# Levels, gate, expert mixing and last MLP as one block on one core

### Which function is being tuned?

```python
# part 1, 2: long convolution, channel mix (not touched)
# part 3: linear attention, then three levels
x = x + linear_attention(layernorm(x))
h = layernorm(x)
for l in range(3):
    h = gelu(h @ cms_w1[l] + cms_b1[l]) @ cms_w2[l] + cms_b2[l]     # 256 -> 1024 -> 256
x = x + h
# part 4: one gate per batch, mixed expert weights, one MLP per batch
h = relu(x @ gate_w1.T + gate_b1)
g = (h @ gate_w2.T + gate_b2).mean(axis=1)                          # 8 batches x 8 experts
mW1 = W1 + einsum('be,efh->bfh', g, TW1)                            # 1024 x 256 per batch
mb1 = b1 + g @ Tb1
mW2 = W2 + einsum('be,ehf->bhf', g, TW2)
mb2 = b2 + g @ Tb2
out = gelu(x @ mW1[b].T + mb1[b]) @ mW2[b].T + mb2[b]
```

### What was edited?

The levels, the gate, the mixing and the last MLP are one stage with all loops written out. The gate of a block runs among the levels of the next pair (blocks 14 and 15: among the first blocks of the last MLP). Four teams of two batches each get logits, biases and mixing of their own; two chunks are mixed at a visit, 21 visits among the levels and 11 in the first seven blocks of the last MLP. The expert weights are read once for each team. One mixing product is now 128 rows by 32 columns (2 batches of 16 rows) over 512, four of them fill the four partition groups of a bank, and the base weights are added at the eviction. The turned block of the gate is stored to memory and read back as the input of the last MLP. A batch's raw weights are laid into the place of the weights of a level that is done. Low halves share their buffer with the whole value.

```diff
+TEAM = 2
+TEAMS = BATCH // TEAM
+SLICES = P // (TEAM * GROUP)          # 4
+CUT = SHARE * D // SLICES             # 512
 class Hidden:
-        self.g = [ph.sb(f"g{n}", [P, BLK]) for n in range(RING)]
-        self.gp = [ph.pair(f"gp{n}", [P, BLK]) for n in range(RING)]
+        for n in range(RING):
+            lo, g = ph.twins(f"gp_lo{n}", [P, BLK])
+            self.g.append(g[:, :])
+            self.gp.append((ph.sb(f"gp_hi{n}", [P, BLK], F32R), lo))
...
     def gelu(self, act, n, f, bias):
-        wait(act, self.lo_done, n - RING + 1)
+        wait(act, self.used, n - RING + 1)
...
+        ODD = {(0, 0): 3, (0, 1): 2, (1, 1): 4, (2, 0): 1, (2, 1): 3}
+        EVEN = {(0, 0): 3, (0, 1): 2, (2, 0): 1}
+        PLACES = [(p, l, b, f) for p in range(3, BATCH) for (l, b), f in (ODD if p % 2 else EVEN).items()]
+        LATE = [(i, 8) for i in range(3)] + [(i, f) for i in range(3, 7) for f in (2, 7)]
...
+            def load_chunks(v):                       # sync
+                for c in (2 * v, 2 * v + 1):
+                    wait(sp, mw_mm, c - 1)
+                    wait(sp, mw_ev, c - 1)
+                    k = c % CHUNKS
+                    sp.dma_start(tw[c % 2][:, :, :].rearrange("p s n -> p (s n)"),
+                                 tw_d[k * P:(k + 1) * P, :]).then_inc(tw_loaded[c % 2], 16)
+                    sp.dma_start(base[c % 2][:, :], base_d[k * P:(k + 1) * P, :]).then_inc(tw_loaded[c % 2], 16)
...
+            for i in range(NBLK):                     # sync, last MLP
+                j = NBLK + i
...
+                if i + 1 < NBLK:
+                    load_hT(i + 1)
+                if i % 2 == 0 and i // 2 + 1 < BATCH:
+                    load_w(i // 2 + 1)
+                late(i, 2)
...
+                    store(out_dram, j - 1)
+                load_res(y_dram, j)
+                late(i, 7)
+                late(i, 8)
...
+            def keep_chunks(v):                       # vector
+                for n, c in enumerate((2 * v, 2 * v + 1)):
+                    dve.wait_ge(mw_mm, c + 1)
+                    wait(dve, mw_stored[n], 16 * v)
+                    dve.tensor_tensor(mw[n][:, :], pT[n][:, :], base[n][:, :], ALU.add).then_inc(mw_ev, 1)
...
+            def gate_turn(j):                         # tensor
+                banks_free(g_taken, j + 1)
+                pe.wait_ge(gate.done, j + 1)
+                for h in range(DH):
+                    for t in range(TT):
+                        last = pe.transpose(pT[h][:, t * P:(t + 1) * P], xg_tokens[:, t, h * P:(h + 1) * P],
+                                            consts["ident"][:, :])
+                last.then_inc(g_turned, 1)
+            def gate_product(j):
+                banks_free(g_summed, j + 1)
+                for m in range(DH):
+                    for k in range(DH):
+                        mm = pe.matmul(pT[m][:, :], gw1[:, k, m * P:(m + 1) * P], xg_T[:, k, :], start=k == 0,
+                                       stop=k == DH - 1)
+                mm.then_inc(g_mm, 1)
+            def spread(t):
+                pe.matmul(pT[0][:, 0:TEAM], esel[:, :], g, start=True, stop=True)
+                for f in range(FT):
+                    pe.matmul(pT[0][:, TEAM * (f + 1):TEAM * (f + 2)], tb1[:, f * P:(f + 1) * P], g, start=True,
+                              stop=True)
+                for b in range(TEAM):
+                    to = pT[1][:, b * D:(b + 1) * D]
+                    pe.matmul(to, gB[:, b, :], tb2[:, :], start=True, stop=False)
+                    mm = pe.matmul(to, ones[0:1, :], eb2[:, :], start=False, stop=True)
+            def mix_chunks(v):
+                banks_free(mw_ev, 2 * v + 2)
+                team = 2 * v // CHUNKS
+                pe.wait_ge(mix_done, 2 * team + 2)
+                for n, c in enumerate((2 * v, 2 * v + 1)):
+                    pe.wait_ge(tw_loaded[n], 32 * (v + 1))
+                    for s in range(SLICES):
+                        rows = P // SLICES
+                        mm = pe.matmul(pT[n][s * rows:(s + 1) * rows, :], mix[team % 2][:, :, :].rearrange("p b r -> p (b r)"),
+                                       tw[n][:, s, :], start=True, stop=True)
+                    mm.then_inc(mw_mm, 1)
...
+                        v = visit(p, l, b, f)          # tensor, in each pass over the tiles of a level
+                        if v is not None:
+                            mix_chunks(v)
```

More of the change, by code:

```diff
@@ L1263, in gelu_levels @@
                       (b2[:, :, :].rearrange("p a b -> p (a b)"), b2_d),
-                      (b2row[:, :], b2row_d.unsqueeze(0).broadcast_to([P, D]))], split)
-        front = Front(ph, n_dram, consts["ident"])
[L1266 to L1270, removed]
-        hid = Hidden(ph)
+                      (b2row[:, :], b2row_d.unsqueeze(0).broadcast_to([P, D])),
@@ new lines, in levels_and_experts @@
+        hp, hf = [], []
+        for b in range(2):
+            lo, x = ph.twins(f"hp_lo{b}", [P, DH, BLK])
+            hp.append((ph.sb(f"hp_hi{b}", [P, DH, BLK], F32R), lo))
+            hf.append(x[:, :, :])
+        hid = Hidden(ph)
+        gate = TokenNorm(ph, "gate")
+        xg = ph.sb("xg", [P, TT * D])
+        hsum = ph.sb("hsum", [P, DH, NBLK])
+        hm = ph.sb("hm", [P, DH, TEAM])
+        gT = ph.sb("gT", [EXPERTS, BATCH])
+        gP = ph.sb("gP", [P, TEAM])
+        gB = ph.sb("gB", [EXPERTS, TEAM, P])
@@ L1303, in _ @@
-            for b in range(2):
[L1304 to L1320, removed]
@@ new lines, in _ @@
+            for b in range(2):
+                load_front(0, b)
+            load_res(x_dram, 0)
+            for p in range(BATCH):
+                mixing(visit(p, 0, 0, 3))
+                if p:
+                    store(y_dram, 2 * p - 1)
+                    load_res(x_dram, 2 * p)
+                    store_hT(2 * p - 2)
+                if p + 1 < BATCH:
+                    load_front(p + 1, 0)
+                mixing(visit(p, 0, 1, 2))
+                if p + 1 < BATCH:
+                    load_front(p + 1, 1)
+                if p:
+                    store_hT(2 * p - 1)
+                mixing(visit(p, 1, 1, 4))
+                if p == BATCH - 1:
+                    load_w(0)
+                mixing(visit(p, 2, 0, 1))
+                if p == BATCH - 1:
+                    load_hT(0)
+                mixing(visit(p, 2, 1, 3))
+                store(y_dram, 2 * p)
+                load_res(x_dram, 2 * p + 1)
+                if p == 2:
+                    load_chunks(0)
@@ L1326, in _, with finish @@
+            store(out_dram, 2 * NBLK - 1)
+            for s in back.stored:
+                sp.wait_ge(s, 16 * NBLK)
         @block.gpsimd
         def _(pool):
[L1328 to L1333, removed]
+            def finish(j):
+                back.rstd(pool, consts, j // 2, j % 2)
+                pool.wait_ge(back.zn_done, j + 1)
+                pool.wait_ge(res_loaded, 16 * (j + 1))
+                z = back.z[j % 2]
+                pool.tensor_tensor(z[:, :, :], z[:, :, :], xres[:, :, :], ALU.add).then_inc(back.added, 1)
@@ L1335, in _, with move @@
+            def move(p, b):
+                j = 2 * p + b
+                pool.wait_ge(front.loaded[b], 16 * (p + 1))
+                back.z_free(pool, p, b)
+                wait(pool, gate.done, j - 1)
+                pool.wait_ge(front.xn_done, j + 1)
+                pool.tensor_tensor(back.z[b][:, :, :], front.x[b][:, :, :],
+                                   b2row[:, :].unsqueeze(1).broadcast_to([P, TT, D]), ALU.add).then_inc(moved, 1)
             for b in range(2):
                 front.rstd(pool, consts, 0, b)
[L1338 to L1348, removed]
+            for p in range(BATCH):
+                if p:
+                    finish(2 * p - 1)
+                move(p, 0)
+                if p:
+                    gate.factors(pool, consts, p - 1, 1)
+                move(p, 1)
+                if p + 1 < BATCH:
@@ L1349, in body @@
                     for b in range(2):
                         front.rstd(pool, consts, p + 1, b)
-                finish(p, 0)
-            passes(pool, body)
-            finish(PAIRSOF - 1, 1)
+                finish(2 * p)
+                gate.factors(pool, consts, p, 0)
+            finish(NBLK - 1)
+            gate.factors(pool, consts, BATCH - 1, 1)
+            for i in range(NBLK):
+                finish(NBLK + i)
         @block.scalar
@@ L1379, in high @@
[L1379 to L1387, removed]
+                act.wait_ge(hf_done[b], 3 * p + l + 1)
+                act.activation(hp[b][0][:, :, :], hf[b], ACT.Identity).then_inc(hhi_done[b], 1)
@@ new lines, in high_late, with gate_apply, gate_take @@
+            def high_late(i):
+                act.wait_ge(hT_loaded[i % 2], 16 * (i // 2 + 1))
+                act.activation(hp[i % 2][0][:, :, :], hf[i % 2], ACT.Identity).then_inc(hhi_done[i % 2], 1)
+            def gate_apply(p, b):
+                j = 2 * p + b
```

(186 more changed lines are left out.)

742 lines of the change are left out of this document (252 added, 490 removed).

### What did one profiled run look like?

The page is one execution under the profiler, slowest core; times in us unless marked ns, Lnnn a source line. Parts: engine busy times, 40 slices in busy tenths (PEclk is TensorE's granted clock), DMA queues, the critical chain, the costliest instruction groups (busy, mean ns, idle before and its releaser), DMA issues. The chain is left out here.

```text
span 3271.3 us, 46567 instructions
## 1 busy us (share of the span) xinstructions
PE 2840.5 (87%) x16210; PEld 2191.8 (67%) x16210; DVE 1820.9 (56%) x3589; ACT 1458.6 (45%) x2386; POOL 868.4 (27%) x663
## 2 busy tenths in 40 slices
PE   3588888877958999949999999999999587699998
PEld 1255555555746777737888888888888444488887
DVE  3588989866745666653434444344443331366665
ACT  1333343415634444425555555555555361254554
POOL 0055566655851112100101011010110110033332
PEclk9799999988989999979999999999999799899999
DMA  1111111013430111030101001010000128613220
GB/s 44 36 39 39 39 39 38 26 56 99 135 112 27 39 38 38 32 125 13 33 7 39 9 29 32 6 38 11 28 26 1 57 65 276 237 58 97 81 74 27
DMA packets 148501, 183.93 MB, mean 56 GB/s; under 512 B 7747, under 2 KB 141973, under 8 KB 143264
## 3 DMA queue, kind: packets, MB, share of 16 engines
q1 hardware_dynamic: 148384, 182.45, 17.1%
HBM read 123.71 MB, written 58.72 MB: 56 GB/s over the span
## 5 line engine op out<-in xcount | busy, mean ns | idle before, releaser
L1213 DVE TENSOR_TENSOR gl_gp_lo<-gl_g,gl_gp_hi 128x512 fp32r<-128x512 f32 x384 | 283.7, 740 | 578.1 <-ACT gl_gp_hi L1207 314.6
L1200 ACT ACTIVATE gl_g<-gl_pg,gl_b 128x512 f32<-128x512 f32 x384 | 262.2, 683 | 338.2 <-PE gl_pg L91 336.2
L89 PE MATMUL gl_pg<-gl_hp_hi,gl_w_lo 128*128 128x512 f32 x768 | 305.7, 398 | 0.0
L90 PE MATMUL gl_pg<-gl_hp_lo,gl_w_hi 128*128 128x512 f32 x768 | 304.4, 396 | 0.0
L91 PE MATMUL gl_pg<-gl_hp_hi,gl_w_hi 128*128 128x512 f32 x768 | 304.2, 396 | 0.0
L1207 ACT ACTIVATE gl_gp_hi<-gl_g 128x512 fp32r<-128x512 f32 x384 | 242.9, 633 | 12.2
L2312 POOL TENSOR_TENSOR hy_pm<-hy_pm 128x1024 f32<-128x1024 f32 x64 | 166.7, 2605 | 173.7 <-DVE hy_pm L2469 173.7
L943 DVE TENSOR_TENSOR la_sT<-la_pS,la_causal 128x512 f32<-128x512 f32 x256 | 158.5, 681 | 81.7 <-PE la_pS L1061 81.7
L89 PE MATMUL gl_pH<-gl_gp_hi,gl_w_lo 128*128 128x512 f32 x512 | 202.6, 396 | 0.2 <-DVE gl_gp_lo L1213 0.2
L91 PE MATMUL gl_pH<-gl_gp_hi,gl_w_hi 128*128 128x512 f32 x512 | 202.5, 396 | 0.0
L90 PE MATMUL gl_pH<-gl_gp_lo,gl_w_hi 128*128 128x512 f32 x512 | 202.5, 396 | 0.0
(11 more groups left out here) (306 smaller groups left out, 6977.6 us busy)
## 6 DMA issues: line engine op xcount, KB each, us to landing
g_tw<-expert_rows_dram SPq DMA_DIRECT2D x16, 1024.0 KB, 5.6
batch_weights<-g_mw SPq DMA_DIRECT2D x16, 1024.0 KB, 9.4
bm_raw<-batch_weights SPq DMA_DIRECT2D x16, 1024.0 KB, 7.3
hy_x<-u_dram SPq DMA_DIRECT2D x16, 512.0 KB, 3.6
hy_x<-u_dram SPq DMA_DIRECT2D x8, 1024.0 KB, 5.3
x_after<-hy_zy SPq DMA_DIRECT2D x8, 1024.0 KB, 4.3
cm_x<-x_after SPq DMA_DIRECT2D x16, 512.0 KB, 4.2
cm_x_res<-x_after SPq DMA_DIRECT2D x16, 512.0 KB, 5.6
```

The source lines that it names most:

```text
L89: pe.matmul(out, w_lo, x_hi, start=start, stop=False)
L90: pe.matmul(out, w_hi, x_lo, start=False, stop=False)
L1200: act.activation(self.g[s][:, :], self.pg[s][:, :], ACT.Gelu_apprx_tanh, bias=bias).then_inc(self.g_done, 1)
L1213: dve.tensor_tensor(self.gp[s][1][:, :], self.g[s][:, :], self.gp[s][0][:, :].bitcast(F32), ALU.subtract).then_inc(self.lo_done, 1)
```

### What were the times without the change?

| | |
|---|---|
| median of 3 runs | 3277.87 us (3272.19 to 3278.03) |
| the profiled execution's own time | 3273.08 us |
| its span in the profile | 3271.3 us |
| PE busy | 2840.5 us, 87% |
| DVE busy | 1820.9 us, 56% |
| ACT busy | 1458.6 us, 45% |
| POOL busy | 868.4 us, 27% |
| DMA | 183.93 MB, 56 GB/s over the span |
| granted clock, mean | 0.947 |

### Faster or slower?

The edit saved 4.6% of the run time.

The changed kernel takes 3125.12 us (median of 4 runs, 3122.54 to 3129.45), the kernel before 3276.72 us on the same chip (4 runs): a ratio of 0.9541, 95% interval 0.9524 to 0.9558. The profiled execution's span went from 3271.3 to 3120.8 us, 150.5 us less.

What follows compares the result with a forecast made beforehand. TensorE was taken to bound the kernel on both sides of the changed stages. 316 us off and 165 us back gave 151 us less, about 3127 us; with 8 us allowed for waits, 3135 us, range 3112 to 3168.

Steps and rivals of the forecast that it cites:

- The interval between the stages, 278 us, goes as a whole: Between the levels and the last MLP: 278 us with only gate, mixing, three starts and loads vanish as a separate stage.
- The turns of x in the last MLP, 14 us, go: Last MLP: 15 or 16 turns of x drop, 0.93 us each, 14 us, since turned x returns from memory.
- Of 25.0 us of waits for low halves 20 go: Last MLP: 20 of TensorE's 25.0 us of waits go, since VectorE loses its norms and the front's start.
- 4 us of slow clock: Last MLP: removing the slow start of TensorE's clock there gives about 4 us.
- Mixing costs 65 us: Mixing inside the stream: 64 chunks cost TensorE 65 us, priced by attention records starting 1.01 us before the next work.
- The gate costs 72 us: Gate inside the stream: each block takes 0.93 + 3.6 = 4.5 us of TensorE, 72 us for 16.
- the biases 28 us: Teams' biases inside the stream: the 2.6 us series repeats, plus about 4.5 us for rows, 28 us for four teams.
- Late waits for loads, 8 us: Last MLP's early blocks: mixing visits meet weight loads, x loads and stores in one queue; 8 us of waits allowed.
- the sum: Whole kernel: 316 us off and 165 us of TensorE work back, net 151 us less, about 3127 us.
- the allowance: Last MLP's early blocks: 8 us for waits in one shared queue, added to the net of about 3127 us.

### Why was the prediction right, and which of its terms were off?

The main cause: between the levels and the last MLP of the kernel before, 278.3 us passed for the gate, the biases and the mixing. TensorE waited for 99.6 us of them, for the starts of the stages, for ScalarE in the gate and for loads in the mixing, and worked for 178.7 us. The changed kernel does this work in about 148 us of TensorE time, inside a stream that TensorE bounds with hardly a gap, and most of the loads lie behind that stream. That is 130 of the 147.0 us by which these stages are shorter. In all, TensorE is idle for 107.2 us less and busy for 39.9 us less.

Three runs bear on it. With the same work in the same stage, but all 21 mixing visits of the levels in one place, the kernel took 3324.75 us in one run, 200 us more and above the kernel before, with 167 us more of waits for chunk loads: it is the spreading that gains. With the four mixing products of a chunk in one partition group it took 3272.36 us in one run, no gain worth naming: the spread work must also be cheap on TensorE. And with three of the gate's four products left out, 41 us of TensorE time, the stages were 40.6 us shorter: what is in the stream is paid one for one.

Point by point:

- **The interval between the stages, 278 us, goes as a whole.** Right. None of its 99.6 us of waits is left; the same work brought 17.3 us of waits in its new places, which are counted below.
- **The turns of x in the last MLP, 14 us, go.** Right: of 16 series one lay in the interval, and the other 15, at 0.93 us, are no longer there.
- **Of 25.0 us of waits for low halves 20 go, and 4 us of slow clock, since VectorE loses its norms.** The sign was right, the size too small. With the norm of x alone left out of the last MLP of the kernel before, it took 38.6 us less, and no such wait was left. TensorE's clock was also lower with those waits than without them (0.94 against 0.97 granted in the last MLP), which the sum of waits doesn't show. The reason given was part of it. The seven waits stand only in the blocks in which VectorE also splits the next batch's weights, and there the norm came late because it met GpSimd's add and copy: it stood 3.56 us until GpSimd, behind the add, gave its rstd, and then ran beside the copy. With GpSimd's order turned round, so that the norm needn't stand, it ran beside both and took 5.16 us instead of 1.37, and the kernel took 3288.17 us, 0.3% more than before.
- **Mixing costs 65 us, priced by the attention's products into partition groups.** Right in kind, a tenth too high: 0.93 us a chunk, 59 us. In the kernel before the mixing and the adding of the base weights held TensorE for 2.56 us 32 times, 82 us, so the new form saves TensorE some 23 us besides the waits. In one partition group a visit of two chunks took 6.98 us instead of 1.85. The Trainium skill, "TensorE: Matmul & The Clock Gate", "Part 3: Packing small matmuls — row/col tiling", says that products whose outputs lie in different groups of 32 partitions run side by side; these two runs agree, with a factor of 3.8.
- **The gate costs 72 us and the biases 28 us.** Both a little too high. Measured: 0.82 us for the turns and, by the run that left three of the four products out, 3.4 us for four, 68 us (the 3.6 us in the sum was a row's length, not the time until the next work ran at its pace); biases 5.0 us and logits 0.25 us for each team, 21 us (the row that priced them stood in a stretch, from 2684.8 to 2702.0 us, with a granted clock of 0.56).
- **Late waits for loads, 8 us.** Mis-sized. The waits are 10.4 us, and with the late loads cut to a quarter the stages were 19.2 us shorter and these waits were gone. The place of trouble was seen rightly. What was left out is what two pauses of 2 us close together do to the products behind them: the granted clock was 0.50 for some 3 us.
- **Not in the sum:** 6.9 us of waits for the gate's first late blocks and for the sums of the gate.

Together: 278 + 14 + 38 + 2 (the slow products at the start of the last MLP) are 332 us off; 68 + 59 + 21 + 19 + 7 are 174 us back. That would be 158 us; measured are 147. The other 11 us were not taken apart by a run of their own. Part of them is seen in the timeline of the changed kernel: before and behind a mixing visit a product starts the next work 0.33 us later instead of 0.23, an estimated 6 us for 32 visits, and the products behind a team's biases run at half clock for some 4 us.

The predicted 3127 us net, 3135 with the allowance, stand so near the measured 3125.12 in part by luck. The gain was put at 316 us, 16 too low, and the cost with the allowance at 173 us, where 174 and the unassigned 11 were paid. Within the cost, work on TensorE was priced 17 us too high and waits with their clock 18 us too low. These errors nearly cancel. Another 3.4 us came off ahead of the stages that were changed.

### What carries over to other kernels?

When one engine bounds the stages on both sides of a stage that waits for transfers, cut that stage's work into small pieces and place them so far apart that each piece's loads land behind other work. Then little but the bounding engine's own time for them is paid, so price exactly that first. A sum of TensorE's waits can be less than they cost, so look at the granted clock behind each wait: here leaving out the cause of 25.0 us of waits gained 38.6 us, and of 10.4 us 19.2. Where VectorE waits for GpSimd, look also at what happens when they no longer wait for each other but run side by side.

### What did the runs show of the hardware that was not expected?

**Short pauses cost TensorE its clock.** Two waits of 1.73 and 1.98 us with a chunk's products of 1.06 us between them were enough: behind them the products of 256 columns started 0.21 us apart instead of 0.12, the lower level of 1.2 GHz, for some 3.3 us. Two single waits of 2.0 and 2.15 us, which ended at 2790.30 and 2693.73, had no such trace: behind them the products of 512 columns start 0.23 us apart, at a granted clock of 1.00, that is 2.4 GHz. In the kernel with all visits in one place the granted clock was 0.50 from 2600 to 2830 us, while visits of 3.9 us of products and 8 to 9 us of waits followed one another.

**It also fell with no wait at all.** Behind a team's biases (2762.27 to 2767.27, products of 8 rows or 1 row) the next products start 0.21 us apart (granted clock 0.50 from 2767.3 to 2771.0), though TensorE's records leave no gap.

```profile
2766.29 1.05 PE L1884 MATMUL t_pT<-t_eb,t_ones 1*128 1x256 f32 x2
2767.27 0.58 PE L1243 MATMUL t_pH<-t_w_hi,t_gp_lo 128*128 128x256 f32 x1
2767.65 0.41 PE L1244 MATMUL t_pH<-t_w_lo,t_gp_hi 128*128 128x256 f32 x1
2767.86 0.41 PE L1245 MATMUL t_pH<-t_w_hi,t_gp_hi 128*128 128x256 f32 x1
```

**VectorE and GpSimd held each other up.** In the kernel before with GpSimd's rstd taken ahead of its add, VectorE's norm (a tensor_scalar from SBUF to SBUF) took 5.16 us for four pieces. The first piece took 2.47 us and ended at 2891.90, just behind GpSimd's add (2891.75); the second ended at 2893.94, just behind GpSimd's copy (2893.78); the last two took 0.40 us each. The Trainium skill, "SBUF — State Buffer", section "Who interferes with whom", says that a tensor_scalar can take the port pair that it shares with GpSimd, and that the one that comes second is then held up for a whole instruction. The trace agrees for these two pieces. The add was held up too, but not by the norm: it took 4.50 us here, 4.52 in the kernel before, where VectorE was idle for its last 2.26 us, and 4.52 with the norm left out, against 2.34 us at the kernel's end beside an idle VectorE. In the kernel before, VectorE's subtractions of low halves ran beside its first 2.26 us (until 2887.12), and it ended 2.26 us behind the last of them, about as long as it takes alone. No run took these subtractions away.
